# A routed-experts layer inside an eight-stage kernel: all hidden products inside the sort, gates by broadcast DMA, stationary down weights

## The chip, the cores and the metric

The kernel runs on one core of a Trainium2 chip. The metric is device time in microseconds; a profiled execution gives the trace that the views below are read from. PE is TensorE (PEld its weight loads), DVE VectorE, ACT ScalarE, POOL GpSimd, SP SyncE, which here only issues transfers.

## The reference

Eight stages follow each other on x of 2048 tokens x 128 (four attentions, four feed-forward layers), each added to x. The change touches stage 1 alone, a feed-forward layer with 64 experts of 32 hidden units:

```python
s = softmax(x @ Wr + br)                         # 2048 tokens x 64 experts
# per expert: sort the scores of its 2048 tokens, cut the sorted list into 32 groups of 64,
# sum each group; of all 32*64 groups keep the 512 with the largest sums
fs = where(kept, s, 0); fs = fs / (fs.sum(experts) + 1e-6)
y  = sum over experts e of fs[:, e] * ((silu(x @ Wup[e] + bup[e]) * (x @ Wgate[e] + bgate[e])) @ Wdown[e] + bdown[e])
x  = x + y
```

x is layer-normed ahead of it; everything is f32.

## The kernel before

`routed_experts` has two scopes. The 2048 hidden units are 16 tiles of 128 (four experts of 32 units each, `HT` = 16), the tokens four groups of 512 (`NG` = 4, `W` = 512).

In the first scope (`f1r` in the trace) PE makes the logits, DVE the softmax, PE turns the scores so that experts lie on partitions (`sT`), and DVE sorts. Each expert's list is in two halves of 1024: partitions 0 to 63 hold the first, 64 to 127 the second, negated. `exchange` (L1347) is one step of a bitonic sort: 45 steps have two directions and are four 128x256 operations, ten have one and are two of 128x512, with a drain behind every step. A cross step (L1359 to L1362) and ten more exchanges merge the halves. Meanwhile PE, ACT and POOL make the hidden products of the first three token groups (`EARLY` = 3, 48 tiles): up (L1258) and gate (L1262) by PE, each with one PSUM buffer; silu (L1290) and the gate's bias (L1293) by ACT; the product into `early` (L1301) by POOL. Behind the sort DVE sums the groups of 64 (L1373), PE turns the sums onto all partitions (L1267), DVE copies them (L1381) and finds the 512th largest by bisection. `keep` (L1411 to L1431) marks the kept ones, once for groups and once for tokens; `fsT` (L1458) holds the kept scores, experts on partitions. PE sums them over experts (L1275) for `recip`.

In the second scope (`f1f`) every tile needs its gate, one row of `fsT` an expert, on the 32 partitions of that expert. PE spreads it by a matmul with a 0/1 matrix (`spread_fs`, L1488), and DVE multiplies (L1545):

```python
nc.tensor.matmul(fs_ps[:, i % 2, :], spread[:, i, :], fs_now[:], start=True, stop=True).then_inc(fs_full, 1)
```

Group three's up and gate products are made here as well (L1512, L1515, L1537, L1571). `down` (L1491) waits for all 16 tiles of a group and makes 4 x 17 matmuls with tokens as the stationary operand and 128 output columns (L1497, L1499). DVE adds to x with `recip` (L1552). The order is set by semaphores alone; each engine works through its program in order, and nothing of the neighbouring stages runs beside.

Of the kernel before, what the change touches and what calls it, by code (L numbers as in the profile page):

```python
# [7 lines left out]
ACT = mybir.ActivationFunctionType  # L8
# [4 lines left out]
P = 128  # L13
# [1142 lines left out]
def routed_experts(nc, name, x, xT, w, consts, norm, spare):  # L1156
# [5 lines left out]

# [7 lines left out]
    BIG = 1e30  # L1170
    with Scope(nc, name) as outer:
        fsT = outer.sb("fsT", [E, N])
        recip = outer.sb("recip", [P, NT])
        wup = outer.sb("up_weights", [P, E * H])
        wgate = outer.sb("gate_weights", [P, E * H])
        bias = outer.sb("biases", [P, 2, HT])
# [3 lines left out]
        spread = outer.sb("spread", [E, HT, P])  # L1180

        with Scope(nc, name + "r") as m:
            wr = m.sb("wr", [P, E])
# [3 lines left out]
            ones = m.sb("ones", [P, P])  # L1187
# [14 lines left out]
            silu, gate = (all_sums[:, c * W:(c + 2) * W].rearrange("p (r n) -> p r n", r=2) for c in (0, 2))  # L1202
# [3 lines left out]
            l_ps = m.ps("l_ps", [P, 2, W])  # L1206
            up_ps = m.ps("up_ps", [P, W])
            gate_ps = m.ps("gate_ps", [P, W])
# [3 lines left out]
            up_moved = m.sem("up_moved")  # L1212
            gate_full = m.sem("gate_full")
            gate_moved = m.sem("gate_moved")
            early_done = m.sem("early_done")
# [9 lines left out]
            fs_ready = m.sem("fs_ready")  # L1225
            totals_made = m.sem("totals_made")

            with nc.Block() as block:
                @block.sync
                def _(sp):  # L1230
                    for dst, src in ((wup, "wup"), (wgate, "wgate"), (bias, "bias")):
                        sp.dma_start(dst[:], w[src]).then_inc(weights_in, 16)
                    for dst, src in ((wdown, w["wdown"]), (bdown, w["bdown"]), (spread, consts["spread_expert"])):
                        sp.dma_start(dst[:], src).then_inc(down_in, 16)
                    sp.wait_ge(down_in, 48)

                @block.tensor
                def _(pe):
                    ident = consts["ident_sb"]
                    for t in range(NT):  # L1240

                        at = 2 * (t % TB) + t // TB
                        mm = nc.tensor.matmul(l_ps[:, at // 8, at % 8 * E:(at % 8 + 1) * E], xT[:, t * P:(t + 1) * P],
                                              wr[:], start=True, stop=True)
# [9 lines left out]
                    for k in range(EARLY * HT):  # L1254
# [5 lines left out]
                        if k:  # L1260
                            pe.wait_ge(gate_moved, k)
                        nc.tensor.matmul(gate_ps[:], wgate[:, i * P:(i + 1) * P], tokens,  # L1262
# [8 lines left out]
                    nc.tensor.transpose(l_ps[:, 0, 0:P], one[:, 0:1].to_broadcast([P, P]),  # L1271
                                        ident[:]).then_inc(least_turned, 1)
                    pe.wait_ge(fs_ready, 1)
                    for t in range(NT):
                        mm = nc.tensor.matmul(t_ps[:, t // 4, t % 4 * P:(t % 4 + 1) * P], fsT[:, t * P:(t + 1) * P],  # L1275
                                              ones[0:E, :], start=True, stop=True)
                    mm.then_inc(totals_made, 1)

                @block.scalar
                def _(act):  # L1280
                    act.wait_ge(shifted, 1)
                    nc.scalar.activation(score[:], score[:], ACT.Exp).then_inc(exps_ready, 1)
                    act.wait_ge(weights_in, 48)
                    for k in range(EARLY * HT):
                        i = k % HT
                        act.wait_ge(up_full, k + 1)
                        if k >= 2:

                            act.wait_ge(early_done, k - 1)
                        nc.scalar.activation(silu[:, k % 2, :], up_ps[:], ACT.Silu,  # L1290
                                             bias=bias[:, 0, i:i + 1]).then_inc(up_moved, 1)
                        act.wait_ge(gate_full, k + 1)
                        nc.scalar.activation(gate[:, k % 2, :], gate_ps[:], ACT.Identity,  # L1293
                                             bias=bias[:, 1, i:i + 1]).then_inc(gate_moved, 1)

                @block.gpsimd
                def _(pool):
                    for k in range(EARLY * HT):

                        pool.wait_ge(gate_moved, k + 1)  # L1300
                        nc.gpsimd.tensor_tensor(early[:, k // HT, k % HT, :], silu[:, k % 2, :], gate[:, k % 2, :],  # L1301
                                                ALU.mult).then_inc(early_done, 1)

                @block.vector
                def _(dve):
# [4 lines left out]
                    for h in range(2):  # L1310
                        tt(score[:, 8 * h:8 * h + 8, :], l_ps[:, h, :].rearrange("p (t e) -> p t e", e=E),
# [15 lines left out]
                    for h in range(2):  # L1327
                        at = slice(h * W, (h + 1) * W)
                        nc.vector.tensor_copy(sT[:, at], t_ps[0:E, h, :])
                        nc.vector.tensor_copy(sT[:, N // 2 + h * W:N // 2 + (h + 1) * W], t_ps[E:P, h, :])  # L1330
                        nc.vector.tensor_copy(halves[0:E, 0, at], t_ps[0:E, h, :])
                        ts(halves[E:P, 0, at], t_ps[E:P, h, :], -1.0, None, ALU.mult)
# [6 lines left out]
                    def exchange(frm, to, k, j):  # L1339

                        turns = 2 if k < n else 1
# [1040 lines left out]
```

## Time and profile before

| | us |
|---|---|
| median of 3 runs | 3938.77 (3935.26 to 3943.11) |
| the profiled execution | 3947.22 |
| its span | 3945.4 |

The span is from the first to the last instruction of the profiled execution. A row's mean is the time of one instruction from start to end; instructions of one engine overlap at their ends, so a sum of means is a little over the time that passes. "Clock" is the TensorE clock that was granted, as a share of 2.4 GHz.

### The profile page before, as it was taken

To read this page: it belongs to the slowest core of one execution; us is meant where nothing else is said; L and a number is where in the kernel's file an instruction comes from. 1 tells how busy PE (TensorE), PEld (TensorE's weight loads), DVE (VectorE), ACT (ScalarE), POOL (GpSimd) and SP (SyncE) were. 2 spreads that over 40 slices of the span, in tenths; PEclk is the share of its full clock that TensorE was granted. 3 is DMA by queue.
4 is the path that set the end of the run, shared out by engine and by line. 5 is a ranking of instruction groups with operands and counts; after the bars stand their busy time and mean duration, and the time that the engine had idled before them with its cause. 6 is when DMAs were issued, how large, how long until landed. Compare 5 with 4: busy or idle time off the path is not lost. (4 is left out here: it accounts for less than half of the span.)

```text
span 3945.4 us, 61576 instructions
## 1 busy us (share of the span) xinstructions
PE 3289.7 (83%) x22625; PEld 1590.3 (40%) x22625; DVE 2419.8 (61%) x4382; ACT 1802.9 (46%) x3345; POOL 392.5 (10%) x551
## 2 busy tenths in 40 slices
PE   5997808969999437574599999999899899999997
PEld 2443204532332326453244444444455444444443
DVE  5775983258886643252466666667433476777776
ACT  2664600025777103232366656656222366666664
POOL 1111600020000243403100000000000000000000
PEclk7998955878999769787699999999899799999998
DMA  3001000011000339405100000000000000000000
GB/s 98 26 26 45 1 0 0 1 54 46 25 14 1 122 102 255 122 38 157 45 12 12 12 12 7 12 12 7 17 16 11 28 12 12 12 12 12 12 12 14
DMA packets 119053, 141.21 MB, mean 36 GB/s; under 512 B 17576, under 2 KB 102584, under 8 KB 116920
## 3 DMA queue, kind: packets, MB, share of 16 engines
q1 hardware_dynamic: 98832, 112.11, 9.4%
q10 hardware_dynamic: 13824, 12.64, 1.1%
q0 software_dynamic: 6144, 12.86, 1.1%
q8 instruction: 187, 3.06, 0.3%
q14 instruction: 66, 0.54, 0.0%
HBM read 82.63 MB, written 37.75 MB: 31 GB/s over the span
## 5 line engine op out<-in xcount | busy, mean ns | idle before, releaser
L903 DVE TENSOR_REDUCE a_neg_max<-a_s_ps 128x1 f32<-128x1024 f32 x512 | 626.8, 1224 | 199.8 <-PE a_s_ps L765 199.5
L765 PE MATMUL a_s_ps<-a_keys,a_q_own 64*128 64x512 f32 x1024 | 561.4, 629 | 41.3 <-issue 30.8
L871 ACT ACTIVATE a_probs<-a_s_ps,a_neg_max 128x1024 f32<-128x1024 f32 x512 | 572.9, 1119 | 13.0 <-DVE a_neg_max L903 12.9
L835 PE MATMUL a_o_ps<-a_probsT,a_values 128*64 128x512 f32 x2048 | 569.4, 620 | 0.0
L913 DVE COPY a_probsT<-a_t_ps 128x512 f32<-128x512 f32 x512 | 353.8, 691 | 339.9 <-PE a_t_ps L848 339.5
L765 PE MATMUL a_s_ps<-a_keys,a_q_swap 64*128 64x512 f32 x1024 | 561.5, 629 | 0.0
L882 ACT COPY a_probsT<-a_t_ps 128x512 f32<-128x512 f32 x512 | 299.5, 585 | 499.4 <-PE a_t_ps L848 492.6
L848 PEld LDWEIGHTS a_t_ps<-all_ident,a_probs 64*128 64x128 f32 x8192 | 296.2, 139 | 421.8 <-issue 416.6
L848 PE MATMUL a_t_ps<-all_ident,a_probs 64*128 64x64 f32 x8192 | 365.9, 229 | 0.4 <-DVE a_probsT L913 0.3
L518 DVE TENSOR_REDUCE a2m_part_max<-a2m_m_ps 128x1 f32<-128x512 f32 x512 | 318.3, 682 | 50.9 <-PE a2m_m_ps L366 47.0
L487 ACT ACTIVATE a2m_probs<-a2m_s_ps 128x512 f32<-128x512 f32 x512 | 265.6, 603 | 132.2 <-PE a2m_s_ps L391 132.0
L518 DVE TENSOR_REDUCE a0m_part_max<-a0m_m_ps 128x1 f32<-128x512 f32 (+3 forms) x384 | 188.8, 550 | 77.0 <-PE a0m_m_ps L366 51.2
L835 PEld LDWEIGHTS a_o_ps<-a_probsT,a_values 128*64 128x64 f32 x2048 | 113.2, 136 | 289.3 <-issue 265.6
L487 ACT ACTIVATE a0m_probs<-a0m_s_ps 128x512 f32<-128x512 f32 (+3 forms) x384 | 169.6, 493 | 130.3 <-PE a0m_s_ps L394 98.5
L366 PE MATMUL a2m_m_ps<-a2m_ks,a2m_qs 72*128 72x512 bf16 x512 | 201.8, 398 | 12.6 <-DMA a2m_qs<-a_q_parts 11.0
L391 PE MATMUL a2m_s_ps<-a2m_qs,a2m_ks 75*128 75x512 bf16 x512 | 193.5, 386 | 9.1 <-DMA a2m_qs<-a2m_shift_parts 6.3
L765 PEld LDWEIGHTS a_s_ps<-a_keys,a_q_own 64*128 64x128 f32 x1024 | 159.2, 194 | 49.9 <-issue 48.9
L806 PEld LDWEIGHTS a_misc<-a_wo_all,a_sums 128*128 128x128 f32 x1024 | 123.9, 191 | 100.3 <-issue 94.0
L927 DVE SCALAR_TENSOR_TENSOR all_x<-a_misc,a_recip,all_x 128x128 f32<-128x128 f32 x512 | 144.2, 344 | 30.1 <-PE a_misc L806 14.4
L765 PEld LDWEIGHTS a_s_ps<-a_keys,a_q_swap 64*128 64x128 f32 x1024 | 159.3, 194 | 0.0
L1131 DVE TENSOR_TENSOR f_hidden<-f_silu,f_lin_ps 114x512 f32<-114x512 f32 x96 | 66.0, 688 | 139.9 <-PE f_lin_ps L1041 139.5
L806 PE MATMUL a_misc<-a_wo_all,a_sums 128*128 (+1 forms) x1024 | 148.3, 288 | 2.7 <-ACT a_sums L892 2.7
(428 smaller groups left out, 4602.2 us busy)
## 6 DMA issues: line engine op xcount, KB each, us to landing
a_q_swap<-a_q_own SPq DMA_DIRECT2D x64, 256.0 KB
f3q_slots<-f3qt_zeros SPq DMA_DIRECT2D x12, 816.0 KB, 11.8
f3ql_block_rows<-f3q_slots SPq DMA_DIRECT2D x36, 272.0 KB
f3ql_w<-in_f_qkv_w ACTq DMA_DIRECT2D x72, 128.5 KB
f3ql_w<-in_f_qkv_w SPq DMA_DIRECT2D x72, 128.5 KB
f3q_results<-f3ql_result SPq DMA_DIRECT2D x36, 256.0 KB, 3.7
a0m_ks<-a_k_parts SPq DMA_DIRECT2D x8, 576.0 KB
a0m_qs<-a_q_parts SPq DMA_DIRECT2D x48, 96.0 KB
```

The costliest lines, as they stand in the source:

```text
L366: mm = nc.tensor.matmul(m_ps[:, i % BANKS, 0:end], qs[u % R][0:ROWS, Q, j, qq * P:(qq + 1) * P], ks[u % R][0:ROWS, j, c * W:c * W + end], ...
L391: mm = nc.tensor.matmul(s_ps[:, i % BANKS, lo:W], ks[u % R][:, j, k * P:(k + 1) * P], qs[u % R][:, Q, j, lo:W], start=True, stop=not diagonal)
L487: nc.scalar.activation(probs[:, t % 2, j, lo:W], s_ps[:, i % BANKS, lo:W], ACT.Exp, scale=SCALE).then_inc(exp_done, 1)
L518: nc.vector.tensor_reduce(part_max[:, h % 2, c, 4 * j + qq:4 * j + qq + 1], m_ps[:, i % BANKS, 0:width(Q, qq, c)], AX_X, ALU.max, negate=T ...
L765: mm = nc.tensor.matmul(s_ps[:, n % 2, half * W:(half + 1) * W], q[half], keys[b][half * DH:(half + 1) * DH, 0 if shared_keys else e, :], ...
L806: mm = nc.tensor.matmul(misc[:, c * P:(c + 1) * P], sums[:, at % 2, c * P:(c + 1) * P], rhs, start=True, stop=True)
L835: mm = nc.tensor.matmul(o_ps[half * DH:(half + 1) * DH, :], values[vb][:, kt, 0:DH] if shared_keys else values[vb][:, kt, e * DH:(e + 1) * ...
L848: mm = nc.tensor.transpose(t_ps[:, half, kt * DH:(kt + 1) * DH], probs[rows, (n - 1) % 4, kt * P:(kt + 1) * P], consts["ident_sb"][rows, r ...
L871: nc.scalar.activation(probs[:, n % 4, :], s_ps[:, n % 2, :], ACT.Exp, bias=neg_max[:, n % 4:n % 4 + 1], accum_out=den[:, at % 4, n % 4:n ...
L882: nc.scalar.copy(probsT[:, group % 2, :, c * P:c * P + DH], t_ps[:, 0, :].rearrange("p (k n) -> p k n", n=DH)).then_inc(moved[0], 1)
L903: nc.vector.tensor_reduce(neg_max[:, n % 4:n % 4 + 1], s_ps[:, n % 2, :], AX_X, ALU.max, negate=True).then_inc(max_ready, 1)
L913: nc.vector.tensor_copy(probsT[:, group % 2, :, c * P + DH:(c + 1) * P], t_ps[:, 1, :].rearrange("p (k n) -> p k n", n=DH)).then_inc(moved ...
```

## The change

All changes are in the routed-experts layer.

- The sort's steps are mirrored: a merge of `k` starts with a step that reads its second operand backwards, and all later ones run one way, so that every step is two 128x512 operations. The last merge stops at a distance of 64.
- All 64 tiles' up and gate products are made during the sort. DVE makes the product itself, one a step, straight from the gate's PSUM with bias and silu; POOL has no part. PSUM for up and gate is doubled. Tiles of group three go to DRAM from a ring of four slots (`leaving`, which is `greater`).
- ACT makes `sT`, ahead of the products. The 16 copies of the sums become four. In `keep` a compare and a multiply become one operation.
- In the second scope SP writes `fsT` to DRAM and loads it back spread: a chunk is four tiles, in four DMAs of 32 partitions, each partition reading the same four rows. A ring holds three chunks. DVE multiplies four tiles at once.
- ACT loads group three's products back once group zero is gated.
- `down` has the weights as the stationary operand and 512 token columns, and starts a chunk at a time; ACT moves the result, PE turns it back, DVE adds. The totals are matmuls with one column.

The core of the diff (renamed semaphores and declarations are left out):

```diff
-                        if k:
-                            pe.wait_ge(up_moved, k)
-                        nc.tensor.matmul(up_ps[:], wup[:, i * P:(i + 1) * P], tokens,
+                        if k >= 2:
+                            pe.wait_ge(silu_done, k - 1)
+                        nc.tensor.matmul(up_ps[:, k % 2, :], wup[:, i * P:(i + 1) * P], tokens,
...
+                    act.wait_ge(halves_taken, 1)
+                    for h in range(2):
+                        for half, rows in enumerate((slice(0, E), slice(E, P))):
+                            last = nc.scalar.copy(sT[:, half * N // 2 + h * W:half * N // 2 + (h + 1) * W],
+                                                  t_ps[rows, h, :])
...
-                        nc.gpsimd.tensor_tensor(early[:, k // HT, k % HT, :], silu[:, k % 2, :], gate[:, k % 2, :],
-                                                ALU.mult).then_inc(early_done, 1)
...
+                    def product():
...
+                        if k >= EARLY * HT + 4:
+                            dve.wait_ge(product_left[i % 4], 16 * (i // 4))
+                        dve.wait_ge(gate_full, k + 1)
+                        dve.wait_ge(silu_done, k + 1)
+                        nc.vector.scalar_tensor_tensor(to, gate_ps[:, k % 2, :], bias[:, 1, i:i + 1],
+                                                       silu[:, k % 2, :], ALU.add, ALU.mult).then_inc(product_done, 1)
+                    def mirror(frm, to, k):
+                        views = [halves[:, v, :].rearrange("p (b n) -> p b n", n=k) for v in (frm, to)]
+                        h = k // 2
+                        tt(views[1][:, :, 0:h], views[0][:, :, 0:h], views[0][:, :, k - 1:h - 1:-1], ALU.max)
+                        first = views[0][:, :, h - 1::-1]
+                        tt(views[1][:, :, h:k], first, views[0][:, :, h:k], ALU.min)
+                        product()
+                        dve.drain()
...
-                    while j:
-                        exchange(src, 1 - src, n, j)
+                    while j >= GS:
+                        exchange(src, 1 - src, j)
...
-                        ts(so_far[0:rows, :], so_far[0:rows, :], room, None, ALU.is_le)
-                        dve.drain()
-                        tt(ti, ti, so_far[0:rows, :], ALU.mult)
+                        nc.vector.scalar_tensor_tensor(ti, so_far[0:rows, :], room, ti, ALU.is_le, ALU.mult)
...
+                    for g in range(NG):
+                        cols = slice(g * W, (g + 1) * W)
+                        sp.dma_start(fs_dram[:, cols], fsT[:, cols]).then_inc(fs_stored[g], 16)
+                    for c in range(NG * PER):
+                        g, at = c // PER, c % PER * CHUNK
+                        if c % PER == 0:
+                            sp.wait_ge(fs_stored[g], 16)
+                        if c >= RING:
+                            sp.wait_ge(gated, c - RING + 1)
+                        for q in range(P // H):
+                            src = fs_rows[q, at:at + CHUNK, g * W:(g + 1) * W]
+                            sp.dma_start(gates[q * H:(q + 1) * H, c % RING, :, :],
+                                         src[None, :, :].to_broadcast([H, CHUNK, W])).then_inc(gates_in[c % RING], 16)
...
+                        for i in range(HT):
+                            if i % CHUNK == 0:
+                                pe.wait_ge(gated, g * PER + i // CHUNK + 1)
+                            mm = nc.tensor.matmul(y_ps[:, g % 2, :], wdown[:, i, :], units(g)[:, i, :],
+                                                  start=False, stop=(i == HT - 1))
+                            if g and i == HT // 2:
+                                turn_back(g - 1)
...
+                    act.wait_ge(gated, PER)
+                    for c in range(PER):
+                        tiles = slice(c * CHUNK, (c + 1) * CHUNK)
+                        act.dma_start(hidden[:, tiles, :],
+                                      hidden_dram[tiles].rearrange("i p n -> p i n")).then_inc(hidden_in, 16)
...
+                        if g == EARLY:
+                            dve.wait_ge(hidden_in, 16 * PER)
+                        for c in range(PER):
+                            n = g * PER + c
+                            dve.wait_ge(gates_in[n % RING], 16 * (P // H) * (n // RING + 1))
+                            tiles = units(g)[:, c * CHUNK:(c + 1) * CHUNK, :]
+                            nc.vector.tensor_tensor(tiles, tiles, gates[:, n % RING, :, :],
+                                                    ALU.mult).then_inc(gated, 1)
+                        if g:
+                            add(g - 1)
+                    add(NG - 1)
```

## Rows read from the trace of the kernel before

**Rows 1.** Stretches: length; busy PE, PEld, DVE, ACT, POOL; clock, DMA share, GB/s.

```profile
391.40:481.10 89.70, 87.43 (x184) 27.17 (x183) 87.39 (x106) 63.80 (x93) 64.69 (x47) 1.00 0.00 1
481.10:522.90 41.80, 0.00 (x0) 0.00 (x0) 39.63 (x96) 0.00 (x0) 0.00 (x0) 0.51 0.00 0
522.90:540.20 17.30, 0.00 (x0) 0.00 (x0) 16.04 (x24) 0.00 (x0) 0.00 (x0) 0.50 0.00 0
540.20:607.60 67.40, 4.15 (x17) 3.46 (x17) 58.67 (x84) 0.00 (x0) 0.00 (x0) 0.50 0.00 0
616.00:645.10 29.10, 27.67 (x32) 9.82 (x32) 10.99 (x16) 0.61 (x1) 0.00 (x0) 0.50 0.00 0
645.10:664.00 18.90, 18.80 (x136) 17.86 (x136) 0.00 (x0) 0.00 (x0) 0.00 (x0) 0.88 0.00 1
757.00:823.30 66.30, 64.03 (x232) 31.04 (x231) 23.59 (x40) 11.43 (x17) 0.00 (x0) 1.00 0.00 1
```

**Rows 2.** DVE groups of 400 to 420 and 490 to 500: count, busy us, mean ns.

```profile
L1347 DVE TENSOR_TENSOR f1r_halves<-f1r_halves 128x256 f32<-128x256 f32 x24 | 19.9, 883 | 0.8 <-issue 0.4
...
L1347 DVE TENSOR_TENSOR f1r_halves<-f1r_halves 128x256 f32<-128x256 f32 x28 | 10.0, 420 | 0.5
```

**Rows 3.** Groups by line of the whole stage, 356 to 824 us.

```profile
L1488 PE MATMUL f1f_fs_ps<-f1f_fs_now,f_spread 64*128 64x512 f32 x128 | 97.4, 925 | 3.2 <-ACT f1f_fs_now L1527 3.2
...
L1571 DVE SCALAR_TENSOR_TENSOR f1f_prod<-f1f_gate_ps,f_biases,f1f_silu 128x512 f32<-128x512 f32 x16 | 12.0, 752 | 25.7 <-PE f1f_gate_ps L1515 25.7
...
L1427 DVE TENSOR_SCALAR f_fsT<-f_fsT,f1r_one 64x2048 f32<-64x2048 f32 x2 | 2.6, 1278 | 0.2
...
L1329 DVE COPY f1r_sT<-f1r_t_ps 64x512 f32<-64x512 f32 x2 | 1.4, 682 | 2.1 <-PE f1r_t_ps L1249 2.1
```

**Rows 4.** DVE in order of time: start, us, line; merge, sums, gate multiply, last add.

```profile
526.16 9.50 DVE L1347 TENSOR_TENSOR f1r_halves<-f1r_halves 128x512 f32<-128x512 f32 x14
...
540.20 1.22 DVE L1373 TENSOR_REDUCE f1r_sums<-f1r_halves 128x16 f32<-128x1024 f32 x1
545.18 3.25 DVE L1381 COPY f1r_all_sums<-f1r_t_ps 128x128 f32<-128x128 f32 x16 [3.77 <-PE f1r_t_ps L1267]
...
605.31 2.28 DVE L1458 TENSOR_TENSOR f_fsT<-f1r_sT,f1r_greater 64x2048 f32<-64x2048 f32 x1
...
822.14 1.13 DVE L1552 SCALAR_TENSOR_TENSOR all_x<-f1f_y_ps,f_recip,all_x 128x128 f32<-128x128 f32 x4 [16.96 <-PE f1f_y_ps L1499]
```

**Rows 5.** PE in order of time in group three.

```profile
756.71 1.13 PE L1512 MATMUL f1f_up_ps<-all_xT,f_up_weights 128*128 128x512 f32 x2
757.68 1.02 PE L1515 MATMUL f1f_gate_ps<-all_xT,f_gate_weights 128*128 128x512 f32 x2
758.63 1.12 PE L1488 MATMUL f1f_fs_ps<-f1f_fs_now,f_spread 64*128 64x512 f32 x2
```

**Rows 6.** DMA issues of the whole trace: KB each, us from issue to landing.

```profile
f3f_results<-f3fl_result SPq DMA_DIRECT2D x12, 256.0 KB, 3.1
...
f3qt_nb<-in_f_qkv_nb SPq DMA_DIRECT2D x1, 384.0 KB, 3.8
```

**Rows 7.** ACT in order of time at the start of the sort.

```profile
387.24 1.28 ACT L1290 ACT_TABLE_LOAD   x1 [6.44 <-PE f1r_up_ps L1258]
388.54 0.69 ACT L1290 ACTIVATE f1r_all_sums<-f1r_up_ps,f_biases 128x512 f32<-128x512 f32 x1
```

**Rows 8.** Stretches with transfers: weights, spread matrix, 64-partition copies, 24-partition loads, leaf stage.

```profile
376.00:378.00 2.00, 0.00 (x0) 0.00 (x0) 1.92 (x3) 0.00 (x0) 0.00 (x0) 0.50 1.03 423
378.50:379.50 1.00, 0.00 (x0) 0.00 (x0) 1.00 (x1) 0.00 (x0) 0.00 (x0) 0.50 1.03 213
1940.50:1942.50 2.00, 1.84 (x16) 0.59 (x11) 1.83 (x3) 1.99 (x5) 0.00 (x0) 1.00 0.89 227
38.00:41.00 3.00, 0.00 (x0) 0.00 (x0) 3.00 (x5) 1.04 (x1) 2.19 (x5) 1.00 0.49 162
...
1480.00:1520.00 40.00, 30.85 (x238) 25.06 (x237) 14.64 (x37) 16.67 (x49) 0.94 (x1) 1.00 0.91 250
```

More of the change, by code:

```diff
@@ L1201, in routed_experts @@
             per_expert = m.sb("per_expert", [E, E])
-            silu, gate = (all_sums[:, c * W:(c + 2) * W].rearrange("p (r n) -> p r n", r=2) for c in (0, 2))
+            silu = all_sums[:, 0:2 * W].rearrange("p (r n) -> p r n", r=2)
+            leaving = greater[:].rearrange("p (r n) -> p r n", r=4)
             norm([(wr[:], w["wr"]), (br[:], w["br"].partition_broadcast(P)), (rank_row[:], consts["rank_row"]),
@@ L1242, in _ @@
                         at = 2 * (t % TB) + t // TB
-                        mm = nc.tensor.matmul(l_ps[:, at // 8, at % 8 * E:(at % 8 + 1) * E], xT[:, t * P:(t + 1) * P],
-                                              wr[:], start=True, stop=True)
+                        mm = nc.tensor.matmul(up_ps[:, at // 8, at % 8 * E:(at % 8 + 1) * E],
+                                              xT[:, t * P:(t + 1) * P], wr[:], start=True, stop=True)
                     mm.then_inc(logits_made, 1)
@@ L1270, in _ @@
                     pe.wait_ge(least_ready, 1)
-                    nc.tensor.transpose(l_ps[:, 0, 0:P], one[:, 0:1].to_broadcast([P, P]),
+                    nc.tensor.transpose(up_ps[:, 0, 0:P], one[:, 0:1].to_broadcast([P, P]),
                                         ident[:]).then_inc(least_turned, 1)
[L1273 to L1277, printed above, removed]
                 @block.scalar
@@ L1282, in _ @@
                     nc.scalar.activation(score[:], score[:], ACT.Exp).then_inc(exps_ready, 1)
+                    act.wait_ge(halves_taken, 1)
[3 more added lines that the diff above has]
+                                                  t_ps[rows, h, :])
+                    last.then_inc(scores_turned, 1)
                     act.wait_ge(weights_in, 48)
-                    for k in range(EARLY * HT):
+                    for k in range(NG * HT):
                         i = k % HT
@@ L1287, in _ @@
                         if k >= 2:
[L1289 to L1300, printed above, removed]
-                        nc.gpsimd.tensor_tensor(early[:, k // HT, k % HT, :], silu[:, k % 2, :], gate[:, k % 2, :],
-                                                ALU.mult).then_inc(early_done, 1)
+                            act.wait_ge(product_done, k - 1)
+                        nc.scalar.activation(silu[:, k % 2, :], up_ps[:, k % 2, :], ACT.Silu,
+                                             bias=bias[:, 0, i:i + 1]).then_inc(silu_done, 1)
                 @block.vector
@@ L1365, in _ @@
                     j = n // 2
-                    while j:
-                        exchange(src, 1 - src, n, j)
+                    while j >= GS:
+                        exchange(src, 1 - src, j)
                         src = 1 - src
                         j //= 2
+                    for _ in range(NG * HT):
+                        product()
                     ranked = halves[:, src, :]
@@ new lines, in _ @@
+                    dve.drain()
+                    for g in range(NG):
+                        if g == EARLY:
[8 more added lines that the diff above has]
+                            add(g - 1)
@@ L2208, in constants @@
     k, q = np.indices((P, P))
-    spread_expert = np.zeros((64, 16, P), np.float32)
-    for e in range(64):
-        spread_expert[e, e // 4, 32 * (e % 4):32 * (e % 4) + 32] = 1.0
     widen = np.zeros((32, 4, P), np.float32)
```

259 lines of the change are left out of this document (113 added, 146 removed).

## Prediction

> **What bounds the kernel now.** The stretches come first [rows 1]. The routed-experts stage does three things one after another: VectorE sorts the router scores (391.4 to 522.9 us) and merges the two halves (to 540.2), then picks the surviving groups (to 607.6), and then TensorE works through the experts' hidden units (616 to 823.3, of which three pieces are shown). Nothing of another stage overlaps it, so a microsecond off any of these is a microsecond off the whole. In the sort and the choice DVE is the busy engine; in the last part PE is, with PE busy 27.7 of 29.1 us and its clock at 0.50, which is the 1.2 GHz level.
>
> Then the sort itself [rows 2]. While POOL multiplies the early products (64.7 us of POOL work in 391.4 to 481.1, none after it [rows 1]) a 128x256 exchange takes 883 ns, afterwards 420 ns: 24 in 20 us against 28 in 10 us. A step of four is 3.33 us in the first stretch and 1.43 in the second. PE and ACT fall silent at the same moment, so the rows alone don't single POOL out; I take it for the cause, since it reads the same memory as an exchange, and keep the other reading as a rival. The Trainium skill, "SBUF — State Buffer", section "Who interferes with whom", says that a VectorE instruction with two SBUF inputs contends with a GpSimd instruction that reads SBUF; by that rule removing POOL's products restores the 420 ns, as the second row already shows.
>
> Last the product rows [rows 3]: 128 matmuls at L1488 do nothing but copy each gate onto 32 partitions, 97.4 us busy. In 616 to 645.1 they are all that PE does, 16 spreads in 27.7 us, 1.73 us each.
>
> **Sort and merge.** The new sort has 55 steps as before, each two 128x512 operations and one product. Seven such pairs take 9.50 us [rows 4], so 1.36 us a step. The reversed reads of the ten mirror steps appear in no row; at twice the time they would add 10 x 1.36 = 13.6 us, at the same rate nothing. I take nothing, since seven steps of changing distance ran at one mean [rows 2], and keep 13.6 for the range. A product is one 128x512 operation with a PSUM input, 752 ns [rows 3], of which about 0.70 shows behind another. So 2.06 us a step, 113.3 for 55.
>
> Can PE keep up? A gate matmul pair starts 0.95 us before the next product and an up pair 0.96 to 0.97 before the gate [rows 5], so up and gate need 1.91 a product, under 2.06. Both PSUM buffers are doubled, and PE was at clock 1.00 under the same matmuls [rows 1]. ACT now does one 0.69 us silu a product instead of two operations. POOL does nothing. The waits put before a product are met before the exchanges in front of it end; the ring of four slots that leave by DMA gives each 256 KB store 4 x 2.06 = 8.2 us, and a store of that size lands in 3.1 [rows 6].
>
> The start moves forward by the four copies that go to ACT, 4 x 0.69 = 2.8 us [rows 3]: 388.6. But ACT does them ahead of the first silu (some 2.3 us), and the table load of 1.28 [rows 7] stands behind them, so silu 0 ends near 393.0 and the first product stalls DVE by 3.1; PE, cold again, costs about 1 more. The merge keeps one cross step (0.76, two operations of 1024 elements at 1.22 like the reduction of [rows 4], a product of 0.75: 3.95) and four exchanges of ten (8.2). Sixty products are then placed; the last four run at PE's pace, two of them already fed: about 5.6. Sum: 388.6 + 4.1 + 113.3 + 3.95 + 8.2 + 5.6 = 523.8 against 540.2 [rows 4]. **16.4 us gained**, with 16 more pairs done.
>
> **Choice.** The 16 transposes of the sums follow a busy PE: 3.7 us at the low level becomes about 2.2 (1.5 gained). Sixteen 128x128 copies (3.25 us [rows 4]) become four 128x512, 4 x 0.69 = 2.75 (0.5). The wait for the last store costs nothing: 3.1 us of landing stand behind 1.2 + 2.2 + 2.75 of other work. In each of two selections a 1.28 us compare goes into the multiply behind it [rows 3]: 2.7. **4.7 us gained.** The score copies wanted here were made 200 us ago.
>
> **Expert part.** Before: from the end of the gate multiply (605.31 + 2.28 = 607.6) to the last add, 823.3 [rows 4]: 215.7 us. Removed: the totals ahead of it, all 64 spreads, group three's up and gate, and 128-column down products. Added: the gates go to DRAM and come back as 16 chunks of 1.05 MB, each in four pieces of 32 partitions; 4.2 MB of hidden units come back; 17 matmuls of 512 columns a group, four transposes; DVE multiplies 16 chunks, 2.3 us each (the 64x2048 multiply of [rows 4]; partitions don't count).
>
> PE at full clock needs 17 x 0.95 [rows 5] and about 1.1 for the transposes (8 instructions at 18.9/136 us [rows 1]): 17.3 a group, 4.3 a chunk. DVE needs 2.6 a chunk. So the rate of the gate pieces decides [rows 8]. Loads over 128 partitions ran at 423 GB/s; the tail of the 64-partition load of the spread matrix at 213 with the engines just as busy (share 1.03 both); two 64-partition copies at 227; DRAM rows repeated onto 24 partitions at 162 with half the engines. A repeated read in itself is no brake: 384 KB of one row set onto 128 partitions landed in 3.8 us [rows 6]. For 32 partitions I take 200, near the 64-partition rows: 5.24 us a chunk. The ends are 162 (6.5) and 423 (2.5).
>
> The page's rule on this ("SBUF — State Buffer", section "Door 1: The DMA port swizzle") speaks against the change: partitions 0 to 31 and 0 to 63 reach the same eight of sixteen ports, and two transfers to different halves aren't fused. Its figure for 32 partitions, 189 GB/s at 1 MiB, would make the sum about 5 us longer. The 213 beside the 423 agrees with the rule.
>
> Sum: store 3.1 [rows 6]; latency of the first pieces about 2.9 (3.8 less 0.9 for its bytes); first chunk 5.2; 15 more 78.6; hidden units between 0 and 9.9 (4.2 MB at 423), taken as 8, since engine time is what they share; last chunk's multiply 2.3, four matmuls 3.8, ACT copy 0.7, transposes 1.1, adds 1.1 [rows 4], hand-overs 0.3. Together 107.1. **108.6 us gained.** The totals matmuls (7 us) hide under the first gate load; without that cover they would cost those 7.
>
> **Sum:** 16.4 + 4.7 + 108.6 = 129.7. The profiled execution took 3947.2 (span 3945.4), so it would take 3817.5; the median, 3938.8, lies 8.4 lower, so I predict **3809**.
>
> **Rivals.**
> - *Pieces fill all ports* (four queued pieces drift apart and run near 423): PE sets the pace, 4 x 17.3 + 8.5 ahead + 5.5 behind = 83, so 24 less: 3785. Against it: the two queued 64-partition copies reached only 227 [rows 8].
> - *PE cold in the expert part.* PE is busy some 75% there. At 1.2 GHz 17 x 1.73 + 2.2 = 31.6 a group, in all about 142: 35 more, 3844. For: the spreads stayed at 0.50 while 95% busy. Against: clock 1.00 at 77% busy in 1480 to 1520 [rows 8], and 0.88 over a down product of 128 rows [rows 1].
> - *Sort at the low clock*: a pair takes 2 x 1.73 = 3.46, 64 of them 221 instead of about 135: 86 more, 3895. Against: clock 1.00 at 97% busy; here it is 93%.
> - *Not POOL but PE and ACT slow the exchanges.* Then they stay 883/420 = 2.1 times as long, a step takes 2.86 + 0.75 = 3.6, and 60 steps 92 more: 3901. For: all three stop together [rows 1]. Against: neither has a place in the exchange.
> - *Gates at about 100 GB/s* (the 32 partitions reach fewer ports): 16 x 10.5 + 20 = 188, 81 more: 3890. Against: 162 on only 24 partitions.
> - *Slower: hot rows.* All sixteen engines read the same 2 KB at once. The change loses from the point where a chunk takes (215.7 + 21.1 - 23) / 16 = 13.4 us, 78 GB/s. At 70 it takes 15.0: about 25 over, 3964. For: no row shows 16 MB from so few addresses. Against: the 384 KB row.
>
> **Chances.** Forecast 0.60 (its own range 3785 to 3833: rate, mirror reads, hidden units); all ports 0.13; cold expert part 0.08; cold sort 0.03; not POOL 0.04; 100 GB/s 0.07; hot rows 0.05. Leaving out the last four, 0.19, gives 3775 to 3855. Faster by over 0.2% (8 us, what a measurement of this kernel can tell) 0.93, within it 0.02, slower 0.05.
>
> **What the profile after would show.** Exchanges of 688 ns from the first step, steps of 2.06, no POOL work; sums reduced near 524; a gate multiply about every 5.2 us with DVE waiting on the gates' DMA; DMA share near 1 at 200 to 230 GB/s in the expert part; PE mostly at 1.00; the stage over near 694. I am wrong if DVE waits on gate matmuls in the sort, if the gates come at 2.5 or over 8 us, or if PE is the last to end each chunk.

## The result and the profile after

After: median 3815.6 us (3811.1 to 3819.8, 4 runs); before, on the same chip: 3938.0 (3935.3 to 3943.1, 4 runs). The ratio is 0.9688, 95% interval 0.9671 to 0.9704: **faster by 122 us**. The forecast was 3809 (3775 to 3855).

The two profiled executions differ by 136 us in span (3945.4 against 3809.3), more than the medians; 13 us of it lie behind the stage, where the mean granted clock was 0.91 before and 0.92 after. So the stage is measured by its own marks: from the first copy of the scores (385.74 before, 386.91 after) to the first statistics of the next stage (824.44 and 701.89). That is 438.7 before, **315.0 after**, 123.7 less.

VectorE of the kernel after in order of time (start us, us, then as in the groups): two steps of the sort, the end of the merge, the choice, the chunks, the end.

```profile
405.30 0.69 DVE L1356 TENSOR_TENSOR f1r_halves<-f1r_halves 128x512 f32<-128x512 f32 x1
405.90 0.68 DVE L1358 TENSOR_TENSOR f1r_halves<-f1r_halves 128x512 f32<-128x512 f32 x1
406.51 0.74 DVE L1341 SCALAR_TENSOR_TENSOR f_early<-f1r_gate_ps,f1r_biases,f1r_all_sums 128x512 f32<-128x512 f32 x1
407.34 1.29 DVE L1348 TENSOR_TENSOR f1r_halves<-f1r_halves 128x512 f32<-128x512 f32 x2
...
522.89 0.75 DVE L1341 SCALAR_TENSOR_TENSOR f1r_greater<-f1r_gate_ps,f1r_biases,f1r_all_sums 128x512 f32<-128x512 f32 x1 [0.97 <-PE f1r_gate_ps L1263]
523.56 1.21 DVE L1390 TENSOR_REDUCE f1r_sums<-f1r_halves 128x16 f32<-128x1024 f32 x1
526.82 2.48 DVE L1396 COPY f1r_all_sums<-f1r_t_ps 128x512 f32<-128x512 f32 x4 [2.06 <-PE f1r_t_ps L1268]
...
583.38 2.28 DVE L1474 TENSOR_TENSOR f_fsT<-f1r_sT,f1r_greater 64x2048 f32<-64x2048 f32 x1
...
597.14 2.29 DVE L1583 TENSOR_TENSOR f_early<-f_early,f1f_gates 128x2048 f32<-128x2048 f32 x1 [3.68 <-DMA f1f_gates<-f_fs]
603.16 2.29 DVE L1583 TENSOR_TENSOR f_early<-f_early,f1f_gates 128x2048 f32<-128x2048 f32 x1 [3.72 <-DMA f1f_gates<-f_fs]
...
692.38 2.29 DVE L1583 TENSOR_TENSOR f1f_hidden<-f1f_hidden,f1f_gates 128x2048 f32<-128x2048 f32 x1 [3.23 <-DMA f1f_gates<-f_fs]
...
699.80 1.13 DVE L1567 SCALAR_TENSOR_TENSOR all_x<-f1f_back_ps,f1f_recip,all_x 128x128 f32<-128x128 f32 x4 [4.09 <-PE f1f_back_ps L1529]
701.89 1.26 DVE L88 BATCH_NORM_STATS2 n_stats<-all_x 128x6 f32<-128x128 f32 x6 [0.97 <-PEq L53]
```

A mirror step is two operations of 0.69 and 0.68 us, its reversed operand included, and a product of 0.74; an exchange step is the same 2.05. The sums start at 523.56 against 540.20 [rows 4], the expert part after 585.66 (583.38 + 2.28), and every chunk's multiply waits for the gates' DMA, 62.5 us over the 16. The stretches, with the columns of [rows 1]:

```profile
401.00:480.00 79.00, 76.72 (x158) 26.67 (x157) 75.42 (x117) 26.93 (x40) 0.00 (x0) 1.00 0.00 0
...
523.56:585.66 62.10, 2.43 (x17) 1.90 (x17) 55.46 (x71) 0.00 (x0) 0.00 (x0) 0.56 0.01 4
585.66:597.14 11.48, 8.87 (x34) 7.33 (x34) 0.43 (x3) 0.00 (x0) 0.00 (x0) 0.50 0.67 161
597.14:621.90 24.76, 16.87 (x30) 6.79 (x31) 9.19 (x5) 0.00 (x0) 0.00 (x0) 0.82 0.99 174
621.90:655.20 33.30, 22.34 (x42) 8.59 (x41) 10.23 (x9) 0.72 (x2) 0.00 (x0) 0.79 1.06 260
655.20:692.40 37.20, 29.18 (x67) 11.75 (x67) 17.06 (x12) 1.04 (x2) 0.00 (x0) 0.95 0.92 181
```

In the sort PE is 97% busy at full clock without POOL; in the expert part PE is busy some 70% of the time and the DMA share is near 1. At 174 to 181 GB/s (260 while the products of the last group come back too) the transfers set the pace. The issues of that part:

```profile
f1f_gates<-f_fs SPq DMA_DIRECT2D x64, 256.0 KB, 9.7
f1f_hidden<-f_hidden ACTq DMA_DIRECT2D x4, 1024.0 KB, 24.1
f_fs<-f_fsT SPq DMA_DIRECT2D x4, 128.0 KB, 2.4
```

### The profile page after: what moved, and what is told of

It reads as the page before. It is cut to its first block and busy times, and to the rows that moved or that the text cites. A ratio compares the mean times of both kernels' runs of the same rounds, so it can differ in the third digit from the quotient of the medians.

```text
span 3809.3 us, 60417 instructions
## 1 busy us (share of the span) xinstructions
PE 3183.1 (84%) x22101; PEld 1516.1 (40%) x22105; DVE 2374.9 (62%) x4262; ACT 1773.5 (47%) x3301; POOL 328.4 (9%) x503
## 5 line engine op out<-in xcount | busy, mean ns | idle before, releaser
L1079 ACT ACTIVATE f_silu<-f_up_ps 114x512 f32<-114x512 f32 x96 | 57.3, 597 | 201.9 <-PE f_up_ps L1041 194.2
```

## The experiments

One run's time wanders with the clock of later stages, so verdicts go by the stage, measured as above (438.7 before, 315.0 after), and by the mean time between the starts of two chunks' multiplies outside of the loads of products (for after and e2 11 gaps, for e11 the first four, for e4, which has no such loads, all 15). All but after and e6 were run once. The diffs show the changed lines that matter, from several places, without what lies between. Times in us:

| kernel | landing | source rows | chunk | stage | run |
|---|---|---|---|---|---|
| after | 32 partitions | 2 KB, 32 times | 5.6 | 315.0 | 3815.6 |
| e2 | 128 | 2 KB, 32 times | 5.8 | 316.3 | 3832.8 |
| e3 | 32 | 2 KB, distinct | 4.9 | 303.7 | 3806.6 |
| e10 | 128 | 2 KB, distinct | 2.7 | 277.2 | 3764.1 |
| e7 | 32 | 8 KB, 32 times | 4.8 | 310.4 | 3804.2 |
| e12 | 128, one DMA a chunk | 8 KB, 32 times | 2.5 | 276.7 | 3780.1 |
| e11 | 128, two queues | 2 KB, 32 times | 5.9 | 312.7 | 3820.8 |
| e14 | 128 | four copies, 8 times each | 5.3 to 6.7 | 331.7 | 3819.4 |
| e4 | 32, no products back | 2 KB, 32 times | 5.9 | 307.7 | 3801.6 |
| e5 | as after, old orientation | | as after | 314.8 | 3817.0 |
| e6 | no gate transfers | | | 276.9 | 3777.5 |
| e13 | e6, old orientation | | | 278.1 | 3775.7 |

**What slowed the exchanges: GpSimd's constants** (the kernel before).

```diff
-nc.gpsimd.tensor_tensor(early[:, k // HT, k % HT, :], silu[:, k % 2, :], gate[:, k % 2, :],
-                        ALU.mult).then_inc(early_done, 1)
+nc.gpsimd.memset(early[:, k // HT, k % HT, :], 0.5).then_inc(early_done, 1)
```

> The kernel before with one instruction changed: GpSimd writes a constant over each of the 48 early gated products instead of multiplying the sigmoid branch by the gate, so that it reads nothing; TensorE, ScalarE and the sort are as before (the expert sums come out of constants). Theory A, GpSimd's reading beside VectorE's is what makes a 256-wide exchange 883 ns instead of 420 ns: the exchanges are near 420 ns from the first step on, some 106 of them (by the mean of 694 ns over 180, 0.59 of them slow) save 463 ns each, the stretch from the first score copy to the sums shrinks from 154.5 us by 45 to 50, and the run is near 3890 us. Rival B, the activity of TensorE and ScalarE (their reads of the same memory) makes the exchanges slow: 883 ns stays while the products are being made, and the run stays within 10 us of 3938. Rival C, GpSimd slows VectorE by being busy at all: in between, the slow exchanges last as long as its constants do.

Its groups by line from 386 to 493 us, and two stretches of its sort:

```profile
L1346 DVE TENSOR_TENSOR f1r_halves<-f1r_halves 128x256 f32<-128x256 f32 x180 | 65.3, 426 | 3.7 <-issue 0.4
...
L1301 POOL MEMSET f_early<- 128x512 f32 x48 | 25.2, 524 | 90.4 <-ACT f1r_all_sums L1293 90.4
```

```profile
391.00:440.00 49.00, 49.00 (x105) 15.32 (x103) 46.31 (x126) 35.08 (x51) 13.64 (x26) 1.00 0.00 1
440.00:476.00 36.00, 36.00 (x77) 11.26 (x76) 34.13 (x79) 26.05 (x38) 9.96 (x19) 1.00 0.00 1
```

PE is 100% busy and ACT works as before, and still the 180 exchanges of 256 columns take 426 ns, not 883 [rows 2]. From the first copy (387.02) to the sums (492.80) it takes 105.8 us instead of 154.5: 48.7 less. Theory A holds, B falls, and POOL's being busy is not enough (its 48 constants took 25.2 us, 524 ns each). The Trainium skill, "SBUF — State Buffer", section "Who interferes with whom", has it so: a VectorE operation with two SBUF inputs contends with a GpSimd operation that reads, not with one that only writes; 426 beside 883 agrees.

The run took 3874.4 us where 3890 was expected. Another 13.1 us went from the expert part, which the edit doesn't touch: behind the gate multiply the same instructions took 203.7 us at a mean clock of 0.83, against 216.8 at 0.77 in the profile of before. So before's expert part, which PE sets, is known to some 13 us only.

**Where the chunks land: all partitions.** The rows of the three weights go in another order, so that partition p holds expert p mod 4 of a tile:

```diff
-for q in range(P // H):
-    src = fs_rows[q, at:at + CHUNK, g * W:(g + 1) * W]
-    sp.dma_start(gates[q * H:(q + 1) * H, c % RING, :, :], src[None, :, :].to_broadcast([H, CHUNK, W]))
+for k in range(CHUNK):
+    src = fs_rows[:, at + k, g * W:(g + 1) * W]
+    sp.dma_start(gates[:, c % RING, k, :], src[None, :, :].to_broadcast([H, P // H, W]))
```

> The kernel after, with the rows of the four experts of a weight tile interleaved (partition p holds expert p mod 4), by another order of the rows of the three weights on the host: each chunk is still four transfers of 256 KB out of the same repeated gate rows, but each fills one tile on all 128 partitions instead of four tiles on 32 partitions. Nothing else differs, and the output is the reference's. Theory A, what a transfer of this kind can reach is set by how few partitions it lands on: a chunk of 1 MB comes every 2.5 to 4 us instead of 5.6, the multiplies wait for TensorE, the expert stage is 85 to 95 us instead of 115.3, and the run is near 3790. Theory B, reading the same 2 KB rows 32 times sets the rate: still 5.0 to 6.0 us a chunk and 110 to 116 us. Theory C, one queue with its transfers in flight gives this rate whatever they carry: as B here, and the same in the run with distinct rows.

First and last chunks of that kernel:

```profile
597.07 2.29 DVE L1583 TENSOR_TENSOR f_early<-f_early,f1f_gates 128x2048 f32<-128x2048 f32 x1 [3.59 <-DMA f1f_gates<-f_fs]
603.26 2.29 DVE L1583 TENSOR_TENSOR f_early<-f_early,f1f_gates 128x2048 f32<-128x2048 f32 x1 [3.89 <-DMA f1f_gates<-f_fs]
...
688.06 2.29 DVE L1583 TENSOR_TENSOR f1f_hidden<-f1f_hidden,f1f_gates 128x2048 f32<-128x2048 f32 x1 [4.61 <-DMA f1f_gates<-f_fs]
692.35 2.29 DVE L1583 TENSOR_TENSOR f1f_hidden<-f1f_hidden,f1f_gates 128x2048 f32<-128x2048 f32 x1 [2.00 <-DMA f1f_gates<-f_fs]
```

The 16 chunks take as long as in after (597.07 to 692.35): theory A fell. Most of the 17 us over after in the run lie elsewhere: the next stage took 132.7 us to its first reciprocal instead of 122.1, with a clock of 0.59 instead of 0.79 in 755 to 840.

**What the chunks read: distinct rows**, onto 32 and then onto all partitions:

```diff
-src = fs_rows[q, at:at + CHUNK, g * W:(g + 1) * W]                                   # e3
+src = hidden_dram[at:at + CHUNK, q * H:(q + 1) * H, :].rearrange("i p n -> p i n")
+sp.dma_start(gates[:, c % RING, k, :], hidden_dram[at + k, :, :])                    # e10
```

> The kernel after, where each of the 64 transfers of 256 KB to 32 partitions reads distinct rows (of the stored products in DRAM, which lie 2 KB a row too) instead of one gate row repeated 32 times, so the products are multiplied by something else than the gates; destinations, sizes, queue and order are those of after. Theory A (the partitions it lands on set the rate) and theory C (the queue does): 5.3 to 6.0 us a chunk without the other loads, and an expert stage of 112 to 118 us. Theory B (the repeated rows set it): 2.5 to 4 us a chunk and 85 to 95 us.

> The kernel after, each gate transfer replaced by one of 256 KB from a stored product tile to all 128 partitions: distinct rows of 2 KB and a landing on all partitions together (the multiplies then use the products instead of gates). Alone, distinct rows gave a steady 4.90 us a chunk and all partitions changed nothing. If the landing on 32 partitions is the second limit, which repeated rows had covered: 2.5 to 4 us a chunk outside of the loads of products, and a stage of 85 to 95 us. If the queue or its packets are: 4.8 to 5.0 again, and 102 to 106 us.

In both runs the products are multiplied by other products instead of gates. Chunks of e3, and its queue late in the stage (packets, MB, share of 16 engines); then the queues of e10 and of e2:

```profile
599.55 2.29 DVE L1582 TENSOR_TENSOR f_early<-f_early,f1f_gates 128x2048 f32<-128x2048 f32 x1 [2.61 <-DMA f1f_gates<-f_hidden]
604.46 2.29 DVE L1582 TENSOR_TENSOR f_early<-f_early,f1f_gates 128x2048 f32<-128x2048 f32 x1 [2.61 <-DMA f1f_gates<-f_hidden]
609.36 2.29 DVE L1582 TENSOR_TENSOR f_early<-f_early,f1f_gates 128x2048 f32<-128x2048 f32 x1 [2.60 <-DMA f1f_gates<-f_hidden]
```

```profile
DMA packets 1887, 3.44 MB, mean 215 GB/s; under 512 B 208, under 2 KB 208, under 8 KB 1887
...
q1 hardware_dynamic: 1887, 3.44, 108.0%
```

```profile
DMA packets 1690, 3.09 MB, mean 386 GB/s; under 512 B 185, under 2 KB 185, under 8 KB 1689
...
q1 hardware_dynamic: 1689, 3.08, 104.8%
```

```profile
DMA packets 1930, 3.51 MB, mean 175 GB/s; under 512 B 219, under 2 KB 219, under 8 KB 1930
...
q1 hardware_dynamic: 1930, 3.51, 91.6%
```

So there are two brakes, and either hides the lifting of the other. Distinct rows onto 32 partitions come every 4.9 us, 215 GB/s; onto 128 at 386 GB/s, 2.7 us, less than the 3.9 that PE needs (15.4 for four chunks in e6). Neither theory alone had foreseen this: e3 was meant to reach 2.5 to 4 if the rows were the only brake, and stayed at 4.9.

A packet, small ones counted, holds an engine for share x 16 x time / packets: 1.08 x 16 x 16 / 1887 = 147 ns in e3 (660 to 676 us), 79 in e10 (630 to 638), and 152 in e2 (670 to 690), where only the repeated reading is left. But in e2 this time isn't fixed. Its share (in tenths) and traffic in slices of half a microsecond from 600 to 620:

```profile
DMA  5555585454568989999995929958997999999999
GB/s 176 180 184 172 168 172 98 152 193 176 180 164 115 176 148 143 213 164 70 168 164 82 119 82 365 176 61 139 168 139 238 389 340 303 270 283 197 172 164 160
```

In the first 6 us the engines were busy little more than half of the time (0.56) and moved 168 GB/s; in the next 6, busy throughout (0.97), 137; and from 615.5 to 619.5, with the first chunk of the second token group, 265 (1.04), all by the same kind of transfer. So a repeated row has no fixed price in engine time: the longer packets look like waiting, and how long it is differs from one chunk's rows to the next. The runs don't separate the repeating from where the rows lie: in after, e2, e4, e11 and e14 the 2 KB rows that a transfer reads lie 8 KB or more apart in DRAM, in e3 and e10 side by side. Repeated 2 KB rows stored side by side were not tried.

**The products' loads taken away.**

```diff
-act.wait_ge(gated, PER)
-for c in range(PER):
-    act.dma_start(hidden[:, tiles, :], hidden_dram[tiles].rearrange("i p n -> p i n"))
-return early[:, g, :, :] if g < EARLY else hidden
+return early[:, g % EARLY, :, :]
```

> The kernel after without the four loads of 1 MB that bring the products of the last token group back from DRAM; the last group multiplies the first group's tiles again, and its sums are not the reference's. Theory A, the gate transfers alone set the pace and share what the engines move with those loads: the four chunks that took 8.0 to 8.7 us each come at about 5.6, the expert stage is 10 to 12 us shorter (103 to 105 us), and the run is near 3804. Rival B, something else than the loads slows the middle (the wait for a free buffer, TensorE at half clock): the stage stays within 3 us of 115.3. It also shows whether the first chunks' pace (6.0 to 7.2 us) turns into the last chunks' (4.5 to 5.6) without these loads between them.

The stage is 7.3 us shorter, not 10 to 12, and the 16 chunks keep one mean pace, 5.89 (596.07 to 684.38), early and late. Theory A stands in kind; its price was too high, since the chunks after the loads no longer come faster (5.3 in after, 5.9 here).

**Long rows, one queue or two.** e7 stores the gates so that a partition's four rows lie together (a second order of the weight rows), e12 does so for transfers onto all partitions and makes one transfer of 1 MB of a chunk's four, e11 is e2 with half of the transfers on ScalarE's queue:

```diff
-fs_dram = nc.dram_tensor(f"{name}_fs", [E, N], F32, kind="Internal").ap()            # e7, e12
+fs_dram = nc.dram_tensor(f"{name}_fs", [NG, E, W], F32, kind="Internal").ap()
+src = fs_dram[g, q * HT + at:q * HT + at + CHUNK, :]                                 # e7
+src = fs_rows[g, :, at * W:(at + CHUNK) * W]                                         # e12
+sp.dma_start(gates[:, c % RING, :, :].rearrange("p a n -> p (a n)"),
+             src[None, :, :].to_broadcast([H, P // H, CHUNK * W]))
+for k in range(CHUNK // 2, CHUNK):                                                   # e11
+    act.dma_start(gates[:, c % RING, k, :], src[None, :, :].to_broadcast([H, P // H, W]))
```

> The kernel after with the gate rows in another order in DRAM, so that the four rows that one partition takes from a transfer lie together: packets of 8 KB instead of 2 KB; 64 transfers of 256 KB to 32 partitions as before, each row still read 32 times, the output the reference's. Theory D, a packet has a fixed cost, so 2 KB packets set the pace: a chunk comes every 3 to 4.5 us outside of the other loads. Theory B (a row read 32 times is slow): 5.5 to 6.1 us as in after. Theory E, the landing and the engines' own bytes per second set it: 4.8 to 5.2 us, as with distinct rows.

> The kernel with interleaved experts and 128-partition transfers (which took as long as after), half of each chunk's four transfers issued from ScalarE's queue instead of SyncE's; the output is the reference's. Theory C (one queue gives about 190 GB/s from repeated rows, whatever it carries): two give more, a chunk every 3 to 4.5 us, and a stage of 85 to 100 us. Theory B (reading the repeated rows is slow however it is asked for): 5.5 to 6 us a chunk and 110 to 118 us. Twice the queue's rate would be 2.8 us a chunk, below TensorE's 3.7.

> The kernel after with both cures at once and the gates still sent by transfers: the four rows of a partition lie together (packets of 8 KB, each row of 8 KB read 32 times), and one transfer of 1 MB a chunk covers all 128 partitions; the output is the reference's. So far: 4.9 us a chunk onto 32 partitions with distinct rows or with 8 KB rows, about 6 with repeated 2 KB rows on either landing, 2.7 with distinct 2 KB rows on all partitions. If long rows cure the repeated reading altogether: chunks wait for TensorE, 3.7 us at the full clock, and the stage takes 75 to 88 us, as without transfers. If repeated reading is limited by bytes and not by packets: 4.8 us or more a chunk and 98 us or more.

A stretch of e7, its VectorE at the start of the last group and its load of the products (KB, us to landing), and chunks of e12:

```profile
604.00:622.00 18.00, 15.86 (x35) 6.27 (x34) 9.02 (x4) 0.00 (x0) 0.00 (x0) 0.98 1.02 216
```

```profile
677.18 6.70 DVE L1582 TENSOR_TENSOR f1f_hidden<-f1f_hidden,f1f_gates 128x2048 f32<-128x2048 f32 x3 [15.76 <-DMA f1f_hidden<-f_hidden]
```

```profile
f1f_hidden<-f_hidden ACTq DMA_DIRECT2D x4, 1024.0 KB, 46.1
```

```profile
604.30 2.29 DVE L1583 TENSOR_TENSOR f_early<-f_early,f1f_gates 128x2048 f32<-128x2048 f32 x1 [0.20 <-DMA f1f_gates<-f_fs]
606.79 2.29 DVE L1583 TENSOR_TENSOR f_early<-f_early,f1f_gates 128x2048 f32<-128x2048 f32 x1 [0.19 <-DMA f1f_gates<-f_fs]
609.29 2.29 DVE L1583 TENSOR_TENSOR f_early<-f_early,f1f_gates 128x2048 f32<-128x2048 f32 x1 [0.20 <-DMA f1f_gates<-f_fs]
```

Long rows, which lie in another order in DRAM, take the second brake away though each is still read 32 times: 4.84 us and 216 GB/s onto 32 partitions (theory E), 2.49 onto 128 (e12, where 2.29 of it is the multiply itself). In e12 the size of the transfers changed too; in e7 it did not. The stage of e7 is still only 4.6 us shorter, as a new wait took the rest: beside packets of 8 KB the loads of the products, 2 KB a packet, landed after 46.1 us instead of 24.1, and DVE sat 15.8 us waiting for them. Two queues changed nothing (6.5, 6.3, 5.2, 5.7 for the first four), so theory C falls.

**Four copies of each row.**

```diff
-sp.dma_start(fs_dram[:, cols], fsT[:, cols])
+for r in range(4):
+    sp.dma_start(fs_dram[:, r, :, cols], fsT[:, cols])
-src[None, :, :].to_broadcast([H, P // H, W])
+src[None, :, :].to_broadcast([8, 16, W])
```

> The kernel with interleaved experts and 128-partition transfers from repeated 2 KB rows (a mean of 6.3 us a chunk), with one change: each gate row is stored in DRAM four times, and a transfer reads each copy 8 times instead of one row 32 times; packets stay at 2 KB, the output the reference's. Theory B1 (many reads of the same row at once slow each other): the chunks come faster, at 2.7 to 4.5 us, and the stage takes 77 to 95 us beside some 3 us for the twelve extra stores. Theory B2 (any short row that is read more than once costs this, however often): 5.5 to 6 us a chunk again, and 110 us or more.

Late in its expert part (share in tenths of 40 slices, packets, the gates' queue):

```profile
DMA  5555555555564444455555555555555555555555
...
DMA packets 1668, 3.21 MB, mean 189 GB/s; under 512 B 99, under 2 KB 99, under 8 KB 1668
...
q1 hardware_dynamic: 1668, 3.21, 52.3%
```

By the pace this is theory B2 (5.3 and more), but the run doesn't decide between them, since its transfers used half of the engines: the share stands at 0.5, and there are 8 packets under 512 B a transfer (99 for 3.21 MB, 12.2 transfers) where e2 has 16 (219 for 13.4). The Trainium skill, "DMA: Bandwidth & Descriptors", section "Rules for kernel authors", says that the slowest dimension of a transfer bounds how many engines it uses; here that is the 8 repeats, and the share of 0.5 agrees. On these engines a packet took 0.523 x 16 x 17 / 1668 = 85 ns, and 189 GB/s is about half of e10's 386, as distinct rows would give; but in 615 to 630 the same transfers stood at 157 GB/s. Nor do 85 ns alone speak for B1, as e2's packets with 32 reads a row were about as short while its share was near 0.5 (518 packets in 599 to 605 at a share of 0.534: 99 ns). That copies with a wider slowest dimension would reach the 2.7 us was not tried.

The stage is 16.7 us longer than that of after: issuing 16 stores instead of four took SyncE 11.3 us instead of 2.4, not 3 more, and the first multiply started at 608.1 instead of 597.1.

**The orientation of the down product**, in after (e5) and where PE sets the pace (e13):

```diff
-mm = nc.tensor.matmul(y_ps[:, g % 2, :], wdown[:, i, :], units(g)[:, i, :], start=False, stop=(i == HT - 1))
+for c in range(4):
+    cols = slice(c * P, (c + 1) * P)
+    mm = nc.tensor.matmul(y_ps[:, g % 2, cols], units(g)[:, i, cols], wdown[:, i, :], start=False,
+                          stop=(i == HT - 1 and c == 3))
```

> The kernel after with the down product in the orientation of before: the tokens' tile is the stationary operand and a product makes 128 columns, four for one of after, so no sums are turned back; the transfers are those of after. The output is the reference's. Theory A (the gate transfers set the pace of the stage): the chunks come as in after, a mean of 6.35 us, and the stage changes only by its tail, between 4 us shorter (no copy and no turning back) and 2 us longer. Rival B (the orientation itself brought part of the gain): TensorE takes longer for a chunk than the transfers do, the multiplies are no longer what its products wait for, and the stage is 10 us longer or more.

> The kernel with one gate tile and no transfers, where TensorE sets the pace (16 us a token group at the full clock), with the down product in the orientation of before: 512 products of 128 columns and as many loads of stationary tokens instead of 128 of 512 columns, and no turning back. The output is the reference's. Theory A, a product of 128 columns takes a quarter of one of 512 and its loads are hidden beside products: the stage stays within 3 us of that kernel's. Rival B, loading a new stationary tile for every 128 columns costs TensorE time: the token groups take 20 us or more, and the stage is 15 us or more longer.

**No gate transfers at all** (e6): a tile holds two units of each of the 64 experts, so one tile of gates serves all sixteen, and the transfers, their ring and their semaphores go; the totals move behind the first group's products.

```diff
-tt(fsT[:], sT[:], greater[0:E, :], ALU.mult)
+for rows in (slice(0, E), slice(E, P)):
+    tt(fsT[rows, :], sT[:], greater[0:E, :], ALU.mult)
-nc.vector.tensor_tensor(tiles, tiles, gates[:, n % RING, :, :], ALU.mult)
+gate = fsT[:, None, g * W:(g + 1) * W].to_broadcast([P, CHUNK, W])
+nc.vector.tensor_tensor(tiles, tiles, gate, ALU.mult)
```

> The kernel after without any gate transfer: the rows of the three weights are put in another order on the host, so that each weight tile holds two units of all 64 experts, and one 128-partition copy of the gates (written by a second multiply of VectorE) stands for every tile; the 16 multiplies read it from memory on the chip. The output is the reference's. Theory A (transfers set the pace of the expert stage): the stage then runs at TensorE's pace, which is 3.7 us a chunk at the full clock and about twice that at half, so 70 to 85 us instead of 115.3, and a time of 3770 to 3790, 0.957 to 0.963 of before and 30 to 45 us under after. Rival B (TensorE at half clock, not the transfers, is near the bound): 95 us or more, and 3795 or more.

TensorE of e6, then of e13, over one token group and the start of the next:

```profile
631.62 1.12 PE L1517 MATMUL f1f_y_ps<-f_fsT,f_down_biases 64*128 64x512 f32 x2
632.67 7.99 PE L1522 MATMUL f1f_y_ps<-f_early,f_down_weights 128*128 128x512 f32 x18
640.50 0.60 PE L1510 MATMUL f1f_back_ps<-all_ident,f1f_yT 128*128 128x128 f32 x4
640.94 6.17 PE L1522 MATMUL f1f_y_ps<-f_early,f_down_weights 128*128 128x512 f32 x14
647.04 1.12 PE L1517 MATMUL f1f_y_ps<-f_fsT,f_down_biases 64*128 64x512 f32 x2
```

```profile
630.54 14.56 PE L1513 MATMUL f1f_y_ps<-f_down_weights,f_early 128*128 128x128 f32 x128
645.02 1.16 PE L1506 MATMUL f1f_y_ps<-f_down_biases,f_fsT 64*128 64x128 f32 x8
646.11 14.56 PE L1513 MATMUL f1f_y_ps<-f_down_weights,f1f_hidden 128*128 128x128 f32 x128
```

e6 took **3777.5** (3770.2 to 3778.0, 4 runs), 0.9604 of before (0.956 to 0.9648, against 0.9671 to 0.9704 for after): faster than before and than after. At the full clock PE never stops between groups, 15.4 us each (631.62 to 647.04). In e13 a group takes 15.6 (64 products of 128 columns, two instructions each, 14.56, biases 1.16): the orientation is worth 0.2 us a group, and theory B of both runs falls. So neither the orientation nor fewer weight loads made after faster. That the spreads' leaving did (97.4 us of PE [rows 3]), and that of group three's products, is read from the rows; no run puts them back.

## Why the forecast came out

**What held.** The sort and merge gave 17.8 us (154.46 before, 136.65 after; forecast 16.4): the step is 2.05 (2.06), the first product stalls DVE by 3.1, the reversed reads cost nothing, the last four products come at PE's pace. Its reason, that POOL's reading doubled the exchanges, was argued from a coincidence in time; e1 shows it. The choice gave 5.3 (62.1 left of 67.4; forecast 4.7). The reversed reads were a guess, since no row had one. The totals' 7.0 us lie under the first gate load, as foreseen. PE's clock was 0.50 up to the first chunk, 0.82 and 0.79 behind it and 0.95 later, and cost nothing, since the multiplies waited for the gates alone.

**What was mis-sized.** The expert part gave 100.4 (215.7 to 115.3), not 108.6. By e4's parts: first chunk 11.5 us (forecast 11.2), 15 chunks at 5.89 without the loads 88.3 (78.6), the loads 6.9 (8), from the last multiply to the end of the adds 8.6 (9.3). The step that was off is the rate: "For 32 partitions I take 200, near the 64-partition rows: 5.24 us a chunk" stands against 178 GB/s and 5.89. The limit by the landing itself was read too low, if anything: 215 GB/s in e3, as the 213 of [rows 8]. (The Trainium skill's "Door 1: The DMA port swizzle", in "SBUF — State Buffer", puts the asymptote of 32 partitions at some 218; the 215 agrees.) The other 1.0 us a chunk is the rival "hot rows" in a mild form. The step that failed in kind is "A repeated read in itself is no brake": in e2 the landing is lifted and the pace stays. It rested on one row, "384 KB of one row set onto 128 partitions landed in 3.8 us" [rows 6]; one such landing doesn't show the pace of 64 in a row. That the rate came within 11% is in part luck: 200 was chosen for the landing, and another brake lay just below. The forecast of the whole missed by 6.6 us: 129.7 us were to go from the stage and 123.5 went, 8.2 fewer in the expert part and 2.0 more in sort and choice; the 215.7 of before are known less well than that (e1).

**The rivals.** "Pieces fill all ports" did not occur (174 to 181 GB/s). Cold clocks in the sort (0.84 in its first 11 us, then 0.95 to 1.00) and 100 GB/s didn't either. That PE and ACT slow the exchanges is refuted by e1.

**Open.** Why 2 KB rows that are read 32 times come at 178 GB/s in the mean (e4; 137 to 265 in stretches of e2), and 8 KB rows don't, no run shows: the repeating, the length of the rows and their place in DRAM were not changed one at a time, and e14 changed the number of engines along with the number of reads.

## What to carry to other kernels

When a broadcast by DMA sets the pace, ask on how many partitions a transfer lands, how long a row it reads again, and how wide its slowest dimension is: here one cure that keeps the result gave 0 (all partitions) or 5 us (long rows), both together, in one transfer a chunk, 38. As fast (276.9 against 276.7 us) and simpler: order the weights on the host so that one tile on the chip serves all, and nothing has to be sent. Before crediting an edit among several, undo it alone: the stationary weights were worth nothing here.

## What the runs showed of the hardware

- 64 transfers of 256 KB in one queue: 4.90 us a MB onto 32 partitions and 2.7 onto 128 from distinct 2 KB rows; 5.6 to 5.9 on either from rows read 32 times; 4.84 onto 32 when the repeated rows were 8 KB, and 2.49 onto 128 in 16 transfers of 1 MB.
- One kind of transfer of repeated 2 KB rows onto 128 partitions moved 168 GB/s at an engine share of 0.56, 137 at 0.97 and 265 at 1.04 (e2: 600 to 606, 606 to 612, 615.5 to 619.5).
- While the products' loads, onto 128 partitions, ran beside those onto 32, the traffic of both together stood at 260 GB/s in after.
- Loads of 2 KB packets on one queue gave way to 8 KB packets on another: 46.1 us to landing (e7), 24.1 beside 2 KB packets.
- The clock of the next stage differed behind two expert parts of one length: 0.79 and 0.59 in 755 to 840, worth 10.7 us up to its first reciprocal. Why, no run shows.
